# Two chained attention layers: the other half of layer 0 in unsplit fp32, in column halves of TensorE

### What is the reference?

```python
# x: (4, 256, 64, 64) fp32; layer 0 and layer 1, each over n = 64*64 positions
xf = x.reshape(b, 256, 4096)
q = einsum('dc,bcn->bdn', q_weight, xf)          # d = 32
k = einsum('dc,bcn->bdn', k_weight, xf)
v = einsum('oc,bcn->bon', v_weight, xf)
attn = softmax(einsum('bdi,bdj->bij', q, k), axis=-1)
x = gamma0 * einsum('bcj,bij->bci', v, attn) + x
f, g, h = (einsum('bcn,oc->bon', x, w) + bias for w, bias in ((wf, bf), (wg, bg), (wh, bh)))
attn = softmax(einsum('bcq,bck->bqk', f, g), axis=-1)
x0 = einsum('bck,bqk->bcq', h, attn)
out = (einsum('bcn,oc->bon', x0, wv) + bv) * gamma1 + x
```

### Which lines change?

The 128 other tiles are all left whole. Their fp32 matmuls wait until four key tiles have their exponentials, and come in one burst: even key tiles write PSUM partitions 0 to 63, odd ones 64 to 127, with only the 64 columns of `u_st` that there are now (unsplit fp32). The existing `fold` adds the two halves. `e_t` and `p_lo` get twelve slots; `p_hi` keeps six, counted over own tiles only. `SUMMED` turns tile numbers into counts of `pv_done`. VectorE's part of the split of `u_st` is gone. `h_rows` moves into partitions 64 to 95 beside `gh0`.

```diff
-RING = 6
+RING, HRING = 12, 6
+GROUP = 4
...
+def order_of_sums():
+
+    done, count = {}, 0
+    for t, (unit, j) in enumerate(TILES):
+        if unit < NOWN:
+            count += 1
+            done[t] = count
+        elif j % GROUP == GROUP - 1:
+            count += 1
+            for key in range(j - GROUP + 1, j + 1):
+                done[SLOT[unit, key]] = count
+    return done
...
-HI, LO = zip(*(WAYS[way] for way in SPLITS))
+HI, LO = zip(*(WAYS[way if unit < NOWN else "w"] for way, (unit, j) in zip(SPLITS, TILES)))
...
-        u_st = sb("u_st", [P, KT, P], F32R)
+        u_st = sb("u_st", [P, KT, 2 * D])
...
                 else:
-                    if j == 0 and unit > NOWN:
+                    if j % GROUP != GROUP - 1:
+                        return
+                    eng.wait_ge(exp_ok, t + 1)
+                    if j == GROUP - 1 and unit > NOWN:
                         eng.wait_ge(gsum_ok, 2 * (unit - NOWN) - 1)
-                    if HI[t] == "whole":
-                        mm = eng.matmul(acc[:, 0, :], u_st[:, j, :].bitcast(F32), e_t[:, t % RING, :],
-                                        start=(j == 0), stop=(j == KT - 1))
-                    else:
-                        eng.matmul(acc[:, 0, :], u_st[:, j, :], hi, start=(j == 0), stop=False)
-                        mm = eng.matmul(acc[:, 0, :], u_st[:, j, :], lo, start=False, stop=(j == KT - 1))
+                    for key in range(j - GROUP + 1, j + 1):
+                        rows = slice(key % 2 * 2 * D, (key % 2 + 1) * 2 * D)
+                        mm = eng.matmul(acc[rows, 0, :], u_st[:, key, :], e_t[:, SLOT[unit, key] % RING, :],
+                                        start=(key < 2), stop=(key >= KT - 2))
                 mm.then_inc(pv_done, 1)
...
             def exps(t):
                 eng.wait_ge(st_psum, t + 1)
                 if t >= RING:
-                    eng.wait_ge(pv_done, t - RING + 1)
+                    eng.wait_ge(pv_done, SUMMED[t - RING])
...
             def hi(t):
                 if HI[t] == "act":
+                    if OWN_NTH[t] >= HRING:
+                        eng.wait_ge(pv_done, SUMMED[OWN_TILES[OWN_NTH[t] - HRING]])
```

### Where does the old version spend its time?

How to read it: one execution, slowest core, us unless ns; L and a number is a source line. 1 busy time by engine, 2 the same in 40 slices (tenths; PEclk the granted TensorE clock), 3 DMA queues, 4 the chain that set the end, 5 groups by cost and what they waited for, 6 DMA issues and landing times.

```text
span 655.0 us, 7606 instructions; the slowest of 8 cores (645.0 to 655.0 us)
## 1 busy us (share of the span) xinstructions
PE 607.5 (93%) x2447; PEld 424.1 (65%) x2447; DVE 489.7 (75%) x778; ACT 514.0 (78%) x1081; POOL 449.3 (69%) x318
## 2 busy tenths in 40 slices
PE   6998889999989999998999999999988999797996
PEld 3556667777767767775777776777665566464552
DVE  1997788887877778677788787487567887797544
ACT  1687888999889998879989978867678787476471
POOL 2900788876457877776878855766778899699381
PEclk7996899999999999999999999999979999899798
DMA  8900000000000000000000000000000000000001
GB/s 233 317 14 0 1 1 2 1 2 1 0 2 0 1 2 1 0 2 0 3 0 1 1 1 0 2 1 1 1 1 0 1 1 1 33 2 16 17 16 48
DMA packets 4999, 11.78 MB, mean 18 GB/s; under 512 B 800, under 2 KB 1120, under 8 KB 4448
## 3 DMA queue, kind: packets, MB, share of 16 engines
q1 hardware_dynamic: 4960, 11.31, 5.4%
HBM read 9.21 MB, written 2.10 MB: 17 GB/s over the span
## 4 chain that ended last, share of the span: by engine, by line
PE 67%; DVE 19%; ACT 8%; issue 4%; DMA 2%; SPq 0%; ACTq 0%
PE mx L487 11%; DVE negmax L924 8%; PE st L515 8%; PE acc_own L535 7%; PE acc_own L536 7%; PE acc_own L537 7%; PE acc L550 4%; PE acc L551 4%; ACT mx L759 3%; PE acc L627 3%; PE acc L628 2%; DVE p_hi L954 2%; DVE nm_cols L938 2%; PE acc L624 2%; ACT e_t L793 2%
## 5 line engine op out<-in xcount | busy, mean ns | idle before, releaser
L429 POOL TENSOR_TENSOR p_lo<-e_t,p_hi 128x512 fp32r<-128x512 f32 x227 | 290.4, 1295 | 153.0 <-DVE p_hi L954 76.2
L924 DVE TENSOR_REDUCE negmax<-mx 128x1 f32<-128x512 f32 x368 | 249.2, 686 | 102.6 <-PE mx L487 101.1
L759 ACT ACTIVATE mx<-mx,negmax 128x512 f32<-128x512 f32 x240 | 159.8, 666 | 46.7 <-DVE negmax L924 43.6
L793 ACT ACTIVATE e_t<-st 128x512 f32<-128x512 f32 x256 | 153.6, 601 | 21.6 <-PE st L515 20.6
L487 PE MATMUL mx<-k_stack,q_stack 96*128 96x512 f32 x368 | 153.5, 426 | 14.6 <-ACT mx L759 12.7
L435 POOL TENSOR_TENSOR p_lo<-e,p_hi 128x1024 fp32r<-128x1024 f32 x51 | 120.9, 2400 | 25.0 <-ACT p_hi L830 15.1
L487 PEld LDWEIGHTS mx<-k_stack,q_stack 96*128 96x128 f32 x368 | 70.6, 192 | 59.2 <-ACT mx L759 33.1
L954 DVE TENSOR_REDUCE p_hi<-e_t 128x512 fp32r<-128x512 f32 x159 | 107.2, 675 | 2.0 <-ACT e_t L793 2.0
L515 PE MATMUL st<-q_stack,k_stack 98*128 98x512 f32 x256 | 105.1, 412 | 3.4 <-ACT e_t L793 2.9
L535 PE MATMUL acc_own<-p_hi,xt_hi 128*128 128x512 f32 x256 | 106.2, 415 | 1.0 <-DVE y L977 1.0
L536 PE MATMUL acc_own<-p_hi,xt_lo 128*128 128x512 f32 x256 | 101.5, 397 | 0.0
(11 more groups left out here) (130 smaller groups left out, 727.3 us busy)
## 6 DMA issues: line engine op xcount, KB each, us to landing
xt_raw<-in_xt SPq DMA_DIRECT2D x4, 1024.0 KB, 14.6
x_own<-in_x SPq DMA_DIRECT2D x4, 512.0 KB, 12.7
x_oth<-in_x SPq DMA_DIRECT2D x4, 512.0 KB, 15.9
out<-y SPq DMA_DIRECT2D x8, 256.0 KB, 2.4
w_vn_sb<-in_w_vn SPq DMA_DIRECT2D x1, 256.0 KB, 5.1
w_v_sb<-in_w_v SPq DMA_DIRECT2D x1, 256.0 KB, 10.9
w_all_sb<-in_w_all SPq DMA_DIRECT2D x1, 128.0 KB, 2.3
w_fgh_sb<-in_w_fgh SPq DMA_DIRECT2D x1, 96.0 KB, 7.2
```

Source lines behind the costliest of these rows:

```text
L429: eng.tensor_tensor(p_lo[:, t % RING, :], e_t[:, t % RING, :], p_hi[:, t % RING, :].bitcast(F32), ALU.subtract).then_inc(lo_ok["pool"], 1)
L759: eng.activation(row_bank(k), row_bank(k), ACT.Exp, bias=negmax[:, kind, s, c:c + 1], accum_out=lpart[:, kind, s, c:c + 1]).then_inc(rowsu ...
L793: eng.activation(e_t[:, t % RING, :], st[:, t % 2, :], ACT.Exp).then_inc(exp_ok, 1)
L924: eng.tensor_reduce(negmax[:, maxima_of(unit), s, c:c + 1], row_bank(k), AX.X, ALU.max, negate=True)\
```

### How fast was the old version?

| | before |
|---|---|
| time, median of 3 runs | 657.06 us |
| profiled execution, its own time | 656.81 us |
| its span on the slowest core | 655.0 us |
| TensorE matmul busy | 607.5 us (93%), 2447 instructions |
| ScalarE busy | 514.0 us (78%) |
| VectorE busy | 489.7 us (75%) |
| GpSimd busy | 449.3 us (69%) |
| L429 GpSimd `p_lo`, mean of 227 | 1295 ns |
| L954 VectorE `p_hi`, mean of 159 | 675 ns |
| L798 ScalarE `p_hi`, mean of 95 | 634 ns |
| L550, L551 TensorE fp32r matmuls of other tiles | 126 each |
| L547 TensorE fp32 matmul of whole other tiles | 4 instructions for 2 tiles, median 592 ns |

### What happened to the run time?

The edit cost 2.3% of the run time.

The changed kernel takes 671.78 us (median of 4 runs, 670.78 to 674.97) where the kernel before took 657.14 us in the same comparison: a ratio of 1.0229, 95% interval 1.0204 to 1.0255. It is 14.6 us slower.

A forecast was written before the change was run, and what follows sets the result against it. The prediction took TensorE to bound layer 0's attention: its need grows by about 17 us and 12 us of waits come back, so +5 us, 662 us, 80% range 643 to 692.

The forecast's parts named there:

- TensorE bounds layer 0: Layer 0's attention: TensorE sets the time, busy 76.22 of 80 us and 53.79 of 55 us in two stretches.
- Two column halves overlap only from one key tile to the next, five steps per burst: Burst of four key tiles: eight instructions in five steps of 0.43 us, 2.13 us, 0.26 us more than the split matmuls.
- Entering and leaving the halved array, 0.3 us a burst: Around each of 32 bursts on TensorE: a guessed 0.3 us per burst, 9 us in all.
- TensorE's own cost: TensorE over 32 bursts: its need grows by about 17 us, 8 us for the matmuls and 9 us for entering and leaving.
- 12 us come back from the freed engines, 4 of them in the last 20 tiles: TensorE's waits once 126 tiles lose their split: 8 us regained, plus 4 in the last 20 tiles, without own tiles as filler.
- 12 to 14 us of stalls: TensorE's stalls in layer 0, put at some 12 to 14 us by instruction counts: 313 in 80 us against 228 in 55.
- two windows: Two stretches of TensorE in layer 0's attention, 80 us with 313 instructions and 55 us with 228, used to estimate stalls.
- A burst holds up the scores; that is in the guess: Scores during a burst, two banks in front of ScalarE: delay counted within the guessed 0.3 us per burst, without its own price.
- If the halves overlap fully, the kernel ends near 643 us: Strongest case for the other side: a burst takes 1.71 us, the same 12 us won back; chance of faster 0.42.

### Why the prediction failed

Forecast: 662 us, slower. Measured: 671.8 us. The direction was right and the loss was three times as large (14.6 against 5 us).

**Main cause.** The loss comes from bunching four key tiles into one burst. With the splits taken away (the low part left out of the computation) and each other tile still summed in its own step by full-width matmuls, the kernel took 653.5 us; with the same matmuls in bursts of four and nothing else changed, 666.2 us: 12.6 us. The halved array in fp32 brings it to 671.8 us, 5.6 us more. The relief of the other engines, with the rings of twelve slots, takes off 3.3 us from the 656.8 us before. The sum is -3.3 + 12.6 + 5.6 = 14.9 us.

The traces of these kernels, medians of the eight cores in us (waits from 75 to 470 us of the span; a wait of weight loads is in part hidden behind the matmul in flight; the stretch is from the first score of tile 20 to that of tile 255):

| | before | splits away, no bursts | full-width bursts of four | changed kernel |
|---|---|---|---|---|
| the stretch | 379.9 | 376.8 | 390.6 | 395.1 |
| of it at 1.2 GHz | 0 | 3.4 | 13.7 | 6.8 |
| TensorE waiting for ScalarE | 43.2 | 43.6 | 57.1 | 68.4 |
| of it, score matmuls | 5.9 | 4.4 | 17.1 | 23.9 |
| ScalarE waiting for scores | 14.4 | 25.3 | 28.2 | 29.7 |

**What the prediction said, step by step.**

- *TensorE bounds layer 0.* Right: with 59 us less on VectorE and 127 us less on GpSimd in 350 us, TensorE did 1407 matmuls in place of 1404.
- *Two column halves overlap only from one key tile to the next, five steps per burst.* Wrong: four steps of 0.43 us, the pairs fully abreast. This saved 0.15 us a burst where 0.26 us more was forecast. The Trainium skill, TensorE: Matmul & The Clock Gate, Part 3, says that tiles which lie in different parts of the array run concurrently, started a few nanoseconds apart. The trace agrees: 256 matmuls of 633 ns on average cover 65.4 us.
- *Entering and leaving the halved array, 0.3 us a burst.* About right: 0.35 us. The Trainium skill, TensorEngine Tiling (Array Packing), Key Properties, says that a change of tiling mode drains the engine; the trace shows what the two changes of a burst cost, 0.35 us, and not the drain itself. By the two steps together TensorE's own cost was forecast at 17 us (0.26 and 0.3 us over 32 bursts are nearer 18) and is 6.3 us.
- *12 us come back from the freed engines, 4 of them in the last 20 tiles.* Too much: 3.3 us in all. TensorE's waits for ScalarE did not fall when the splits were taken away alone (a median of 43.2 us before, 43.6 us after). Most of them are row tiles that wait for a bank that VectorE's maximum and ScalarE's exponential have to pass first; that this latency does not shorten when the engines have less to do is a reading of the trace, not tested. The forecast's 12 to 14 us of stalls do not follow from its two windows either: at the rate of the second, 313 matmuls take 75.5 of the 80 us of the first, which leaves 4.5 us there and some 20 us over the stretch. And the last 20 tiles gained little and then lost: from the first score of tile 236 to that of tile 255 the median core took 27.8 us before, 27.3 us with the splits taken away alone, 31.3 us with full-width bursts and 32.1 us in the changed kernel. So 4.0 of the 13.8 us that bursts add to the stretch lie in its last 20 tiles, where no own sums fill the steps that bursts leave empty.
- *A burst holds up the scores; that is in the guess.* This is the step that failed. It was named and given no price, and it is the largest term: 12.6 us. In the burst read closely, ScalarE ran out of work after one exponential and one row sum in 1.9 us without new scores and stood idle for 0.60 us; afterwards TensorE waits for it, with two score banks and two row banks between them. TensorE's waits for ScalarE rise from 43.6 to 57.1 us, nearly all at the score matmuls. That bunching costs 12.6 us is shown; that it does so by starving ScalarE is in part argued, as ScalarE's waits for scores rise by only 2.9 us. Some 3 us of the 12.6 are the clock, an estimate: five cores of eight spent 13.7 us of the stretch at 1.2 GHz, and without bursts no core more than 6.8 us. Between cores with 6.8 us each, bursts still add 9.6 us or more.
- *If the halves overlap fully, the kernel ends near 643 us.* The condition came true and the kernel was slower, since this way left the bunching out too. Its number also counts too little for the visits: 657 us, less 5 for the overlap, plus 9 for the visits, less 12, are 649 us.

The size of TensorE's own cost was overestimated by 11 us and the relief by 9 us. These two misses nearly cancelled, which was luck: with both sized right the sum would have been +3 us, 660 us. The bunching was missing from it as a whole.

Two things bear on how bunching acts, and neither settles it. Bursts of two key tiles in the changed kernel took 671.1 us although they visit the halved array twice as often, some 11 us more of TensorE's own time by estimate: either shorter bursts cost much less, or the longer visits fill time in which TensorE would have waited. And in the run with full-width bursts the scores were set apart, so that no two follow each other: TensorE made them, in the steps of own tiles, after three of the six sums and not before. That took away 14 us of the scores' waits on core 1, added 18 us to those of the row tiles, and left the time at 668.5 us. So two scores in a row are not what the 12.6 us come from; other orders were not tried. Nor was a third score bank: all eight PSUM banks are taken.

### What carries over to other kernels?

Work that TensorE does between two hand-overs to a slower engine is not only a cost; it is the filler that gives that engine time. Before bunching it, hold the burst against what lies in the banks in front of the consumer: here, with two banks for scores and two for row tiles, ScalarE stood idle for 0.60 us before the first score behind a burst of 1.9 us. When three engines lose 230 us of work and the fourth sets the time, count what the fourth waited for, and ask whether it waited for a busy engine or for a latency. A wait that disappears from one row of the waits is gone only if the sum over the rows fell.

### What did the runs show of the hardware?

- Two fp32 matmuls of 64 columns in different column halves (128 rows, 512 moving columns) run fully abreast: eight instructions in four steps of 0.43 us, where a full-width fp32 instruction alone takes 0.43 us (1.02 us for two, the last of them 0.59 us).
- One visit to the halved array costs 0.33 to 0.35 us beside its streaming, whether two or four key tiles are in it.
- The same instruction mix with only the order of six of eight matmuls changed had five of eight cores at 1.2 GHz for 13.7 us of layer 0, against at most 6.8 us. On one core the drop came behind a stretch in which TensorE was busy 4.04 of 6 us; a core of the changed kernel was busy 4.78 of 6 us and then 4.47 of 7 us there and stayed at full clock.
- A core with 13.7 us of that stretch at 1.2 GHz took 390.8 us for it where one with 6.8 us took 388.9 us: 7 us at the lower level cost about 2 us.
